# Decoder layer: cross-attention's tables issued behind the maxima's rows of a step instead of at its head

## The edit

The call that issues the five transfers goes from the head of step 14, ahead of the MT1 rows, to behind that step's MT0 rows. Sizes, targets and semaphores stay.

```diff
                 if s.n == 0:
                     raw_weights_in()
-                if s.n == NB - 2:
-                    cross_tables_in()
                 if (p + 1).inside():
...
                 if s.inside():
                     maxima_in(i, "MT0", 0, s)
+                if s.n == NB - 2:
+                    cross_tables_in()
                 if p.inside():
```

## The program it belongs to

```python
x = _layernorm(x + attn(x, qkv_w, qkv_b, proj_w, proj_b))        # 16 heads of 16, rotary positions
x = _layernorm(x + xattn(x, ctx_1024, Wq, bq, Wk, bk, Wv, bv))   # softmax(q k^T / 16) v
x = _layernorm(x + ffn(x, ...))                                  # 16 experts, top 2, and a shared one

# in attn, for each sequence and head:
attn = jax.nn.softmax(q @ k.T * hd ** (-0.5), axis=-1)
out = attn @ v
```

## The kernel as it stood

| | |
|---|---|
| time, median of 3 runs | 921.17 us (913.04 to 924.26) |
| profiled execution: time, span | 917.67 us, 915.8 us |
| TensorE matmul busy | 794.2 us, 87% |
| VectorE busy | 627.2 us, 68% |
| ScalarE busy | 466.1 us, 51% |
| DMA, mean over the span | 183 GB/s |
| self-attention in the trace | to about 355 us |
| step 14 of it | from about 295 to 319.6 us |

### Its profile

How to read it: one execution, slowest core, us unless ns; L and a number is a source line. 1 busy time by engine, 2 the same in 40 slices (tenths; PEclk the granted TensorE clock), 3 DMA queues, 4 the chain that set the end, 5 groups by cost and what they waited for, 6 DMA issues and landing times. The chain is left out here.

```text
span 915.8 us, 19359 instructions
## 1 busy us (share of the span) xinstructions
PE 794.2 (87%) x6006; PEld 647.2 (71%) x6007; DVE 627.2 (68%) x1469; ACT 466.1 (51%) x1100; POOL 407.2 (44%) x424
## 2 busy tenths in 40 slices
PE   2689999999999585899999986999979999999992
PEld 2466666666666343788888984788769999888872
DVE  5467888878888341566776766866538777747776
ACT  2126677777777381456555552245325545422344
POOL 5343443543442003677777730377720000067783
PEclk9678999999999698899999998999999999999996
DMA  8765888888887986466666433367635545434544
GB/s 246 232 178 177 253 257 270 242 264 270 255 264 222 283 247 101 88 140 145 148 147 139 117 115 115 135 195 250 216 118 173 172 155 169 149 97 135 159 133 137
DMA packets 195539, 167.36 MB, mean 183 GB/s; under 512 B 82768, under 2 KB 180432, under 8 KB 191824
## 3 DMA queue, kind: packets, MB, share of 16 engines
q1 hardware_dynamic: 178832, 139.22, 53.3%
q0 software_dynamic: 6144, 16.79, 5.7%
q10 hardware_dynamic: 10496, 10.49, 3.4%
HBM read 86.10 MB, written 75.89 MB: 177 GB/s over the span
## 5 line engine op out<-in xcount | busy, mean ns | idle before, releaser
L785 DVE TENSOR_REDUCE neg_m<-ps_s 128x2 f32<-128x512 f32 x256 | 161.7, 683 | 35.1 <-PE ps_s L475 34.9
L642 ACT ACTIVATE probs<-ps_t 128x512 f32<-128x512 f32 x256 | 144.1, 601 | 63.2 <-PE ps_t L481 58.9
L2221 POOL DMA_INDIRECT w_gu<-expert_outputs,pos x64 | 65.5, 1023 | 152.0 <-DMA expert_outputs<-low 133.3
L475 PE MATMUL ps_s<-k_stack,q_stack 48*128 48x256 f32 x512 | 106.7, 324 | 22.7 <-issue 8.8
L475 PEld LDWEIGHTS ps_s<-k_stack,q_stack 48*128 48x128 f32 x512 | 73.6, 196 | 70.1 <-issue 52.4
L111 PE MATMUL ps_f<-w_cross,w_sgu 128*128 128x512 f32 x504 | 122.4, 392 | 0.6 <-issue 0.6
L481 PE MATMUL ps_t<-q_stack,k_stack 49*128 49x256 f32 x512 | 107.6, 324 | 2.3 <-ACT probs L642 2.3
L111 PEld LDWEIGHTS ps_f<-w_cross,w_sgu 128*128 128x128 f32 x504 | 92.0, 188 | 18.8 <-issue 0.7
L827 POOL TENSOR_TENSOR w_dn<-w_dn 128x512 f32<-128x512 f32 x32 | 41.6, 1300 | 128.6 <-DVE w_dn L721 128.6
L111 PE MATMUL ps_g<-w_qkv,x_hl 128*128 128x512 f32 (+1 forms) x384 | 87.6, 375 | 12.0 <-DVE w_qkv L709 11.2
L2210 POOL DMA_INDIRECT expert_rows<-x_all,pos x64 | 67.5, 1055 | 38.0 <-issue 19.2
(11 more groups left out here) (219 smaller groups left out, 1707.4 us busy)
## 6 DMA issues: line engine op xcount, KB each, us to landing
q_stack<-stacks SPq DMA_DIRECT2D x16, 896.0 KB, 5.6
k_stack<-stacks SPq DMA_DIRECT2D x16, 896.0 KB, 8.5
stacks<-q_hl SPq DMA_DIRECT2D x48, 256.0 KB, 2.7
stacks<-k_hl SPq DMA_DIRECT2D x48, 256.0 KB, 3.2
expert_rows<-no_rows ACTq DMA_DIRECT2D x16, 640.0 KB, 5.9
low<-expert_rows SPq DMA_DIRECT2D x79, 128.0 KB, 2.1
expert_outputs<-low SPq DMA_DIRECT2D x79, 128.0 KB, 1.7
x2T_parts<-x_hl SPq DMA_DIRECT2D x32, 256.0 KB, 2.3
```

What stands on the lines that cost most here:

```text
L475: by_query = pe.matmul(ps_s[(H * s.n + n) % SCORES][:, k * N:(k + 1) * N], q[q_rows, slab, k * P:(k + 1) * P], kk[q_rows, slab, :], start= ...
L642: act.activation(probs[:, n % RING], ps_t[n % 2].rearrange("p (t q) -> p t q", t=TT), ACT.Exp).then_inc(exp_done, 1)
L785: dve.tensor_reduce(neg_m[c][:, :, row], ps_s[(H * s.n + n) % SCORES].rearrange("p (t k) -> p t k", t=TT), AX.X, ALU.max, negate=True).the ...
L2221: pool.indirect_dma_start(out=moved[t][:, k, :], out_offset=None, in_=ys, in_offset=bass.IndirectOffsetOnAxis(ap=pos[:, k, t:t + 1], axis= ...
```

## On the chip

The edit hardly moved the run time (-0.41%).

| | before | after |
|---|---|---|
| time, median of 20 runs | 919.42 us (909.62 to 924.26) | 915.33 us (910.04 to 923.95) |
| ratio, 95% interval | | 0.9959 (0.9939 to 0.9978) |
| profiled execution, span | 915.8 us | 912.1 us |

The interval is worth 2.0 to 5.6 us of 919.42, with 3.8 us in the middle: a small gain, clear of the noise. The ratio and its interval go by the executions in the faster of two states alone and the medians by all twenty, so the medians lie a little further apart, by 4.1 us.

The account below looks back on a forecast made before the run. TensorE's 8.67 us stall in step 14, waiting for MT1 rows issued behind the tables, was taken to lie wholly on the path; 8.7 less about 1.5, some 7 us, gives 914 us from 921.17, between 906 and 921.

Parts of the forecast that it names:

- the wait that goes: Step 14, ahead of head 8: MT1 rows issued 6.1 us earlier leave 0 to 1 us of TensorE's 8.67 us wait.
- what comes back: At the next step's start, paced by transfers, or where tables precede the following MT1 rows: 1 to 2 us return.
- The stack loads: End of step 14: stack loads move up by 6.1 us, k_stack landing about 311 at the latest instead of 317.05.
- The rival: Transfers as a whole bound this stretch; moved tables delay next step's MT1 rows by 8 us, stall only moves: 922 us.

## Looking back

### Why the prediction came out in range, and what in it was wrong

The forecast was 914 us from 921.17, a gain of 7; measured were 915.33 us from 919.42, a gain of 3.8 (2.0 to 5.6). The direction and the first term of the sum, the wait that goes, were right; the second, what comes back, was too small. That half of the forecast gain was left owes something to luck: by the two waits alone the profiled executions would have gained 0.8 us (7.76 less 6.97), and the clock, which the prediction did not count, gave 2.95 us on top and took 1.48 back. The range of 906 to 921 us took in any gain from nothing to 15 us.

**The main cause of the outcome.** Taking the tables from the head of step 14 took TensorE's wait ahead of head 8 from 8.67 to 0.92 us, and most of that came back at the next wait: TensorE stood 6.97 us ahead of step 15 for the MT0 maxima's rows, 4 KB each. These stood in SyncE's queue behind two stack loads and two 256 KB stores of head outputs, and the stores shared the transfer engines with ScalarE's clears of 640 KB. With the stores alone put behind the rows the wait was 3.12 us, with the clears alone moved to earlier steps 1.68, with both 0.49; the kernel then took 0.9937, 0.9899 and 0.9869 of the time before, against 0.9959 with the change. The last two are clear of the changed kernel's interval (0.9939 to 0.9978), the first is not.

**The wait that goes.** Predicted was that the MT1 rows, issued some 6 us earlier, would leave 0 to 1 us of the 8.67. 0.92 us were left.

**The stack loads.** Predicted was that they move up by 6.1 us. Measured from head 6 of step 14, a product ahead of all that was changed, `k_stack` was issued 5.67 us later before the change and 2.61 after: 3.06 us earlier. Once the tables no longer filled SyncE's time, it ran into a wait of its own, 1.8 us for the key parts that the load reads. That it still landed near the 311 us of the prediction is chance: it was issued later than forecast, and it took 10.3 us and not 11.9.

**What comes back: the step that failed.** The prediction let 1 to 2 us come back at the next step and took `k_stack`, landing at about 311, for the transfer that sets its start. `k_stack` did land at 311.8, but the rows behind the stores came at 315.3. And `k_stack` alone would have cost more than 1 to 2 us, since TensorE was done at 308.3: with the stores put behind the rows it was `k_stack` that ended the wait, of 3.12 us. That the MT0 rows follow the stack loads and the stores on one queue could be read from the code, and was left out. So was the third thing that moved: the clears are issued at fixed heads of a step, so a stall taken away pulls them into a stretch that is already full (over 310 to 320 us the transfer engines were busy all the time in both kernels, with 342 GB/s after the change and 289 before).

**What was not counted on the other side.** After a pause of 8.67 us heads 8 to 15 ran at a granted clock of 0.50 (1.2 GHz) and took 9.46 us; behind a pause of only 0.92 us they ran at 1.00 and took 6.51, 2.95 us less. TensorE so reached the end of step 14 at 308.3, not at about 311. By the Trainium skill, "TensorE: Matmul & The Clock Gate", section "What's actually happening", the clock follows how busy TensorE has lately been; the trace agrees in that the level fell during the wait in both kernels (before the change to a mean of 0.56 over 304 to 306 us, after it to 0.68 over 310 to 311 us).

The account of the profiled executions, from head 6 of step 14 to the start of the next block:

```
wait ahead of head 8          10.67 - 2.91             = +7.76
heads 8 to 15, full clock      9.46 - 6.51             = +2.95
wait ahead of step 15                                    -6.97
step 15                       14.43 - 15.91            = -1.48
step 16 and the block's end   21.47 - 21.72            = -0.25
sum                           56.03 - 54.02            = +2.01
```

Step 15 is slower since the wait now stands right ahead of it: about 5 us of it ran at the clock's lower level, where before the change the lower level fell on the second half of step 14 and only about 2 us of step 15 (0.84 over 321 to 322 us before the change, 0.70 over 320 to 321 after it). In the last line two things nearly cancel: step 16 ran at a clock of 0.50 over 335 to 350 us after the change and at 1.00 before it, but before it TensorE stood 5.99 us at the end of the block, and after it 0.30. 2.0 us are the lower end of the measured interval; of the other 1.7 us between the two spans (915.8 and 912.1) 0.6 lie ahead of head 6 of step 14, and 1.1 behind the start of the next block, where their cause stays open.

**The rival.** Feared was that the tables delay the next step's MT1 rows by the same 8 us, so that the stall only moves. A stall did come, but ahead of step 15 and for the MT0 rows, of 6.97 us; ahead of head 8 of step 15, where the MT1 rows are needed, TensorE did not wait (its products begin at 323.54 us with no idle time before them). The tables had a part in it: issued a whole step later, they left 4.90 us, and the kernel took 0.9961 of the time before, no different from the change. The prediction had the queue work in order. But with the tables issued behind the rows SyncE's queue moved 1258 packets from the rows' issue to their use, and with the tables a step later 774, so part of the tables passed before TensorE had its rows. What let them pass was not isolated.

### What to carry to other kernels

When one wait on a transfer is taken away, list every transfer that the next wait needs, all that stands ahead of it on its queue and what follows right behind it, and ask which other queues now issue sooner because the engine that paces them no longer stops. A few kilobytes that an engine will wait for go ahead of bulk stores on the same queue (here the wait fell from 6.97 to 3.12 us), and bulk that nobody needs soon (here clears) goes to a stretch where the transfer engines are not full. A gain is counted at the next block's start, not at the wait that went.

### What was not expected of the hardware

Two rows of 4 KB took 11.6 us from issue to use while the transfer engines carried 264 GB/s over 302 to 310 us and 342 over 310 to 320: their size did not set that time, but what stood ahead of them and what the other queue moved beside them. Even transfers issued behind them cost them some 2 us.

The granted clock can take longer to come back than the pause that lost it. With the tables one step later, TensorE paused 4.90 us, its products began again at 317.09, and the clock was still 0.50 over 325 to 330 us; step 15 took 18.96 us against 14.43 before. With the change, after a pause of 6.97 us, it was back sooner (0.94 over 320 to 325 us), and the step took 15.91. So the shorter pause had the longer recovery. Nor does the clock fall only behind such pauses: with the clears moved to earlier steps it fell to 0.54 over 311 to 312 us, behind a wait of 1.68 us, and with the stores behind the rows as well it was 0.50 over 318 to 321 us, where no wait of TensorE since head 6 of step 14 had been longer than 1.06 us.
